# Static engine order tables of a fused token-mixer, Mamba and mixture-of-experts kernel: units moved a few places

### What is the reference?

```python
h = _L0_tok_ref(x, ...)                    # 8 items, 256 tokens, model width 256: exp-weighted mixing, layer norm
h = jnp.concatenate([h, txt], axis=1)      # 384 tokens an item
h = h + _L0_attn_ref(_layernorm(h), ...)   # Mamba: conv of 4 taps, scan over 16 states, inner width 512
h = h + _L0_ffn_ref(_layernorm(h), ...)    # 2 loops over 8 experts, hidden width 512, top 2 of 4 groups
```

### Which lines change?

START and PERIOD are replaced by tables of the same units in another order, from a search in which the durations were varied at random. Most units move by a few places. No instruction, buffer or wait condition differs. The core of the diff:

```diff
 START = {
     "SP": """
...
-        w1_load.5 x_load+ w1_load.6 w1_load.7 w2_load.0 w2_load.2 w2_load.4 w2_load.6 w1_again.0 w1_again.1
-        c_rows c_load.0 c_load.1 w1_again.2 w1_again.3 c_load.2 c_load.3 w1_again.4 c_load.4 w1_again.5
...
+        w1_load.7 c_rows w2_load.2 w2_load.4 w2_load.6 w2_plain.3 w1_again.0 w1_again.1 w1_again.2 w1_again.3
+        c_load.0 w1_again.4 c_load.1 c_load.2 x_load+ w2_plain.5 c_load.3 w1_again.5 w1_again.6 w2_plain.7
...
     "POOL": """
-        pow1 pow2 beta w1_scale w2_scale w1_low.0 c_times.0 w1_low.1 c_times.1 w1_low.2 c_times.2 w1_low.3
-        c_times.3 w1_low.4 c_times.4 w1_low.5 c_times.5 w1_low.6 c_times.6 w2_low.0 c_times.7 w2_low.2 c_times.8
-        w1_low.7 c_times.9 w2_low.4 w2_low.6 c_times.10 c_times.11 pow1+ pow2+ c_times.12 beta+ c_times.13
-        c_times.14 c_times.15 pow3 pow4 low_h.0.0 low_h.0.1 low_h.2.0
+        pow1 pow2 w1_scale w2_scale w1_low.0 beta w1_low.1 c_times.0 c_times.1 w1_low.2 w1_low.3 c_times.2
+        w1_low.4 c_times.3 c_times.4 w1_low.5 c_times.5 c_times.6 w1_low.6 w2_low.0 w1_low.7 c_times.7 c_times.8
+        c_times.9 c_times.10 c_times.11 pow1+ pow2+ c_times.12 c_times.13 c_times.14 c_times.15 w2_low.2
+        w2_low.4 w2_low.6 pow3 pow4 low_h.0.0 low_h.0.1 beta+ low_h.2.0
...
 PERIOD = {
...
     "PE": """
-        cast.1- down.1.1-- up.3.0-- down.1.2-- widen_z.1- cast.2- down.2.0-- up.3.1-- down.2.1-- widen_z.2-
...
-        down.7.1-- cast.9- down.7.2-- project.1 cast.10- turn_z.1.0-- turn_z.1.1-- turn_z.1.2-- project.2
...
-        turn_z.0.1- turn_z.0.2- delta.3 up.15.1-- down.14.1-- down.14.2-- down.15.0-- down.15.1-- up.0.0-
-        down.15.2-- up.0.1- cast.0 widen_z.0 logits.0- up.1.0- up.1.1- down.0.0- down.0.1- up.2.0- down.0.2-
...
+        down.1.1-- cast.1- down.1.2-- up.3.0-- widen_z.1- down.2.0-- cast.2- up.3.1-- up.4.0-- down.2.1--
...
+        cast.9- down.7.1-- down.7.2-- project.1 turn_z.1.0-- turn_z.1.1-- project.2 turn_z.1.2-- cast.10-
...
+        turn_z.0.2- delta.2 up.15.1-- delta.3 up.0.0- down.14.1-- down.14.2-- down.15.0-- down.15.1-- up.0.1-
+        down.15.2-- up.1.0- widen_z.0 cast.0 logits.0- up.1.1- up.2.0- down.0.0- down.0.1- down.0.2- up.2.1-
...
     "ACT": """
...
-        silu.15.1-- abs.3 high.0- silu.15.2-- silu.15.3-- ex ln silu.0.0- silu.0.1- hi.0.0- y_init silu.0.2-
...
+        silu.15.1-- high.0- silu.15.2-- abs.2 silu.15.3-- silu.0.0- abs.3 ex silu.0.1- ln hi.0.0- silu.0.2-
...
     "DVE": """
...
-        add.6.1-- db.8.0- scan.8.0- db.8.1- add.6.2-- add.7.0-- scan.8.1- db.9.0- add.7.1-- add.7.2-- scan.9.0-
-        tok_kv.0 db.9.1- zn.1.0-- zn.1.1-- zn.1.2-- tok_kv.1 scan.9.1- low.1-- tok_kv.2 db.10.0- shift.1--
...
+        add.6.0-- scan.8.0- db.8.1- add.6.1-- scan.8.1- db.9.0- add.6.2-- add.7.0-- tok_kv.0 add.7.1-- add.7.2--
+        scan.9.0- zn.1.0-- zn.1.1-- tok_kv.1 zn.1.2-- db.9.1- scan.9.1- low.1-- tok_kv.2 db.10.0- shift.1--
```

More of the change, by code:

```diff
@@ L53 @@
     "SP": """
-        w1_load.0 w1_load.1 w1_load.2 w2_plain.1 w2_plain.3 w2_plain.5 w2_plain.7 txt_load+ w1_load.3 w1_load.4
-        w1_load.5 x_load+ w1_load.6 w1_load.7 w2_load.0 w2_load.2 w2_load.4 w2_load.6 w1_again.0 w1_again.1
-        c_rows c_load.0 c_load.1 w1_again.2 w1_again.3 c_load.2 c_load.3 w1_again.4 c_load.4 w1_again.5
-        w1_again.6 c_load.5 w1_again.7 c_load.6 w2_again.0 c_load.7 w2_again.2 c_load.8 c_load.9 c_load.10
-        w2_again.4 w2_again.6 c_load.11 c_load.12 x_load++ c_load.13 c_load.14 c_load.15 c_rows+ c_load.0+
+        w1_load.0 w1_load.1 txt_load+ w1_load.2 w1_load.3 w2_plain.1 w1_load.4 w1_load.5 w1_load.6 w2_load.0
+        w1_load.7 c_rows w2_load.2 w2_load.4 w2_load.6 w2_plain.3 w1_again.0 w1_again.1 w1_again.2 w1_again.3
+        c_load.0 w1_again.4 c_load.1 c_load.2 x_load+ w2_plain.5 c_load.3 w1_again.5 w1_again.6 w2_plain.7
+        c_load.4 w1_again.7 c_load.5 w2_again.0 c_load.6 w2_again.2 c_load.7 c_load.8 c_load.9 c_load.10
+        w2_again.4 c_load.11 c_load.12 c_load.13 c_load.14 w2_again.6 x_load++ c_load.15 c_rows+ c_load.0+
         c_load.1+
@@ L62 @@
         project.0 project.1 project.2 project.3 mix.0 mix.1 turn_mixed mix_out turn_x2.0 turn_x2.1 widen_x.0
[L63 to L70, removed]
+        widen_x.1 widen_x.2 widen_x.3 dbc delta.0 delta.1 delta.2 delta.3 cast.0 widen_z.0 widen_z.1 widen_z.2
+        cast.1 cast.2 y_add.0 y_add.1 cast.3 y_add.2 cast.4 widen_z.3 y_add.3 cast.5 project.0+ y_add.4 cast.6
@@ new lines @@
+        project.1+ cast.7 y_add.5 y_add.6 project.2+ cast.8 y_add.7 cast.9 project.3+ mix.0+ y_add.8 cast.10
+        mix.1+ y_add.9 cast.11 turn_mixed+ mix_out+ y_add.10 cast.12 y_add.11 y_add.12 turn_x2.0+ cast.13
+        cast.14 turn_x2.1+ y_add.13 cast.15 y_add.14 widen_x.0+ widen_x.1+ y_add.15 y_add.16 widen_x.2+
+        widen_x.3+ mamba_out.0 dbc+ mamba_out.1 delta.0+ delta.1+ mamba_out.2 delta.2+ delta.3+ turn_z.0.0
+        turn_z.0.1 turn_z.0.2 up.0.0 logits.0 up.0.1 up.1.0 up.1.1 widen_z.0+ cast.0+ up.2.0 down.0.0 down.0.1
@@ L71 @@
+        up.2.1 down.0.2 down.1.0
     """,
     "ACT": """
[L73 to L80, removed]
+        tok_exp.0 tok_exp.1 tok_exp.2 ew_exp tok_exp.3 ytt x2t.0 x2t.1 tap.0 tap.1 u.0 tap.2 tap.3 u.1 u.2 u.3
@@ new lines @@
+        dt a_prep abs.0 abs.1 abs.2 abs.3 ex ln sz.0 sz.1 decay.0 w1_split.0 decay.1 w1_split.1 y_init decay.2
+        w1_split.2 decay.3 w1_split.3 w1_split.4 sz.2 decay.4 sz.3 decay.5 w1_split.5 tok_exp.0+ decay.6 decay.7
+        w1_split.6 w2_split.0 tok_exp.1+ w1_split.7 decay.8 tok_exp.2+ decay.9 tok_exp.3+ decay.10 w2_split.2
+        decay.11 w2_split.4 ytt+ decay.12 decay.13 decay.14 x2t.0+ decay.15 x2t.1+ tap.0+ tap.1+ w2_split.6
+        tap.2+ u.0+ tap.3+ u.1+ u.2+ u.3+ dt+ abs.0+ abs.1+ abs.2+ abs.3+ ex+ high.0 silu.0.0 silu.0.1 silu.0.2
@@ L81 @@
+        hi.0.0 silu.0.3 silu.1.0 hi.0.1 silu.1.1 silu.1.2 silu.1.3 lg_exp.0 ln+ silu.2.0 silu.2.1 decay.0+
+        silu.2.2 silu.2.3 y_init+ hi.2.0 hi.2.1
     """,
     "DVE": """
-        mask tok_kv.0 tok_kv.1 tok_kv.2 tok_kv.3 pick tok_y.0 tok_y.1 w1_max.0 w1_max.1 w1_max.2 tok_stats
-        tok_norm w1_max.3 tok_x2 w1_max.4 w1_max.5 w1_max.6 w1_max.7 conv.0 conv.1 conv.2 conv.3 w2_max.0
-        w2_max.2 w2_max.4 w1_top bc xb.0 xb.1 xb.2 xb.3 w2_max.6 ope del w1_scale w2_top db.0.0 scan.0.0 db.0.1
@@ L86 @@
[L86 to L94, removed]
+        tok_kv.0 mask tok_kv.1 tok_kv.2 tok_kv.3 tok_y.0 tok_y.1 w1_max.0 w1_max.1 w1_max.2 w1_max.3 tok_stats
@@ new lines @@
+        tok_norm w1_max.4 tok_x2 conv.0 conv.1 w1_max.5 conv.2 conv.3 w1_max.6 pick w2_max.0 w1_max.7 w1_top bc
+        xb.0 w2_max.2 xb.1 xb.2 xb.3 ope w2_max.4 del w1_scale w2_max.6 w2_top db.0.0 scan.0.0 db.0.1 scan.0.1
+        db.1.0 scan.1.0 db.1.1 scan.1.1 db.2.0 w2_scale scan.2.0 db.2.1 scan.2.1 db.3.0 scan.3.0 db.3.1 scan.3.1
+        db.4.0 scan.4.0 db.4.1 scan.4.1 db.5.0 scan.5.0 db.5.1 scan.5.1 tok_kv.0+ db.6.0 scan.6.0 db.6.1
+        scan.6.1 db.7.0 scan.7.0 tok_kv.1+ db.7.1 scan.7.1 db.8.0 scan.8.0 tok_kv.2+ db.8.1 scan.8.1 db.9.0
@@ new lines @@
+        tok_kv.3+ scan.9.0 db.9.1 tok_y.0+ scan.9.1 db.10.0 scan.10.0 db.10.1 tok_y.1+ scan.10.1 db.11.0
+        scan.11.0 db.11.1 scan.11.1 tok_stats+ db.12.0 tok_norm+ scan.12.0 db.12.1 tok_x2+ scan.12.1 db.13.0
+        scan.13.0 db.13.1 scan.13.1 db.14.0 scan.14.0 db.14.1 scan.14.1 db.15.0 scan.15.0 db.15.1 scan.15.1
+        conv.0+ conv.1+ finish.0 finish.1 conv.2+ conv.3+ bc+ out_stats.0 xb.0+ out_stats.1 out_stats.2 xb.1+
+        out_norm zn.0.0 zn.0.1 zn.0.2 xb.2+ xb.3+ low.0 ope+ shift.0 h_scale.0.0 z h_scale.0.1 del+ weigh.0
@@ L95 @@
+        add.0.0 add.0.1 db.0.0+ scan.0.0+ db.0.1+ h_scale.2.0 scan.0.1+
     """,
     "POOL": """
-        pow1 pow2 beta w1_scale w2_scale w1_low.0 c_times.0 w1_low.1 c_times.1 w1_low.2 c_times.2 w1_low.3
-        c_times.3 w1_low.4 c_times.4 w1_low.5 c_times.5 w1_low.6 c_times.6 w2_low.0 c_times.7 w2_low.2 c_times.8
-        w1_low.7 c_times.9 w2_low.4 w2_low.6 c_times.10 c_times.11 pow1+ pow2+ c_times.12 beta+ c_times.13
-        c_times.14 c_times.15 pow3 pow4 low_h.0.0 low_h.0.1 low_h.2.0
+        pow1 pow2 w1_scale w2_scale w1_low.0 beta w1_low.1 c_times.0 c_times.1 w1_low.2 w1_low.3 c_times.2
@@ L104 @@
     "SP": """
-        c_load.2- c_load.3- c_load.4- c_load.5- c_load.6- c_load.7- c_load.8- c_load.9- c_load.10- txt_load
-        c_load.11- c_load.12- x_load+ c_load.13- c_load.14- c_load.15- c_rows c_load.0 c_load.1 store--
+        c_load.2- c_load.3- c_load.4- c_load.5- c_load.6- c_load.7- c_load.8- c_load.9- c_load.10- c_load.11-
+        txt_load c_load.12- c_load.13- c_load.14- c_load.15- x_load+ store-- c_rows c_load.0 c_load.1
     """,
     "PE": """
-        cast.1- down.1.1-- up.3.0-- down.1.2-- widen_z.1- cast.2- down.2.0-- up.3.1-- down.2.1-- widen_z.2-
@@ L110 @@
-        up.4.0-- cast.3- down.2.2-- up.4.1-- down.3.0-- cast.4- down.3.1-- up.5.0-- down.3.2-- widen_z.3-
```

(82 more changed lines are left out.)

### Where does the old version spend its time?

The page is one execution under the profiler, slowest core; times in us unless marked ns, Lnnn a source line. Parts: engine busy times, 40 slices in busy tenths (PEclk is TensorE's granted clock), DMA queues, the critical chain, the costliest instruction groups (busy, mean ns, idle before and its releaser), DMA issues. The chain is left out here.

```text
span 1709.6 us, 24171 instructions
## 1 busy us (share of the span) xinstructions
PE 1531.2 (90%) x8696; PEld 1078.4 (63%) x8696; DVE 1369.0 (80%) x2117; ACT 1097.9 (64%) x1727; POOL 855.6 (50%) x490
## 2 busy tenths in 40 slices
PE   6476789999989999899989999999989999789989
PEld 4243456666766666666766666666766676567767
...
GB/s 271 85 110 55 16 24 139 102 107 21 93 142 77 70 31 128 115 107 21 91 145 81 66 28 134 113 107 21 93 142 74 67 20 136 117 100 10 1 1 10
DMA packets 46148, 139.62 MB, mean 82 GB/s; under 512 B 5690, under 2 KB 26684, under 8 KB 45900
## 3 DMA queue, kind: packets, MB, share of 16 engines
...
## 5 line engine op out<-in xcount | busy, mean ns | idle before, releaser
L440 PE MATMUL YP<-W,HH 128*128 128x256 f16 (+1 forms) x3840 | 628.4, 315 | 7.3 <-POOL HH L1168 5.5
L440 PEld LDWEIGHTS YP<-W,HH 128*128 128x128 f16 (+1 forms) x3840 | 509.5, 135 | 98.1 <-POOL HH L1168 12.0
L440 PE MATMUL HP<-ZNT,W 128*128 128x384 f16 x3072 | 552.6, 332 | 11.4 <-ACT HF L738 9.5
L1129 POOL TENSOR_TENSOR ST<-ST,CB 128x1536 f32<-128x1536 f32 x128 | 449.4, 3511 | 94.9 <-DVE ST L939 94.3
L939 DVE TENSOR_TENSOR_SCAN ST<-DA,MP 128x768 f32<-128x768 f32 x256 | 448.1, 1751 | 19.8 <-ACT DA L712 5.1
L1168 POOL TENSOR_TENSOR HH<-HF,HH 128x768 f16<-128x768 f32 x128 | 218.0, 1730 | 461.1 <-DVE HF L1011 461.1
L440 PEld LDWEIGHTS HP<-ZNT,W 128*128 128x128 f16 x3072 | 301.2, 99 | 227.1 <-issue 29.9
L712 ACT ACTIVATE DA<-DEL,CHAN 128x383 f32<-128x383 f32 x512 | 270.7, 602 | 51.3 <-DVE ST L939 50.5
L926 DVE TENSOR_TENSOR MP<-DU,MP 128x768 f32<-128x768 f32 x256 | 245.1, 957 | 15.6 <-PE MP L440 3.6
L738 ACT ACTIVATE HH<-HP,UNSCALE 128x384 f32<-128x384 f32 x256 | 142.6, 578 | 169.5 <-PE HP L440 88.0
L1058 DVE SCALAR_TENSOR_TENSOR Z<-YP,COMB,Z 128x256 f32<-128x256 f32 x384 | 166.9, 475 | 82.1 <-PE YP L440 81.3
...
## 6 DMA issues: line engine op xcount, KB each, us to landing
...
CB<-rows_c SPq DMA_DIRECT2D x128, 192.0 KB, 3.1
...
```

What stands on the lines that cost most here:

```text
L440: return nc.tensor.matmul(out_, lhsT, rhs, start=(k == 0), stop=(k == n - 1))
L1129: g.tensor_tensor(ST[:, s % RING], ST[:, s % RING], CB[:, n % CBS, :].unsqueeze(1).to_broadcast([P, M, T]), ALU.mult).then_inc(hc_made, 1)
```

### How long did it take before?

| | value |
|---|---|
| median of 3 runs | 1714.91 us (1710.92 to 1716.37) |
| profiled execution's own time | 1711.41 us |
| its span in the trace | 1709.6 us |
| mean granted TensorE clock, share of full | 0.953 |
| TensorE busy | 1531.2 us (90%) |
| VectorE busy | 1369.0 us (80%) |
| ScalarE busy | 1097.9 us (64%) |
| GpSimd busy | 855.6 us (50%) |

### Did it help?

About level: a run takes 0.43% less time than it did.

The kernel after takes 1707.22 us (median of 17 runs, 1703.32 to 1712.31), the kernel before 1714.91 us (17 runs beside them, 1710.92 to 1719.76). The ratio is 0.9957, with a 95% interval of 0.9946 to 0.9968; of 1714.91 us that is 7.4 us faster. The profiled execution after took 1707.22 us, with a span of 1705.4 us. The spans of the two profiled executions differ by 4.2 us only (1709.6 and 1705.4), so the traces show a little less than the medians.

What follows compares the result with a forecast made beforehand. The prediction took TensorE to bound the steady part, and the scan of item 0 on VectorE to pace the start. Its terms summed as 1714.9 - 8 + 2 = 1709 us, range 1694 to 1728 us.

Steps and rivals of the forecast that it cites:

- the steady period gains and the start loses: Whole run: six full periods and a partial one gain about 8 us, the start loses 2 us.
- the change can only work on the 11.5 us that are left per period: Steady period: TensorE is busy 190.5 of 202 us; with the same instructions, only the remaining 11.5 us can shrink.
- the casts and projections would wait less: Steady period: TensorE loses part of 7.1 us of waits for casts and projections; 1.2 us per period counted.
- perhaps one c_times, 3.5 us: Start: c_load.0 and c_times.0 stand later, costing 3.5 us; moved w2_low units give part back, 2 us lost.
- ScalarE's slack covers the extra table change: Steady period: silu.0.1 between ex and ln adds one table change, 1.28 us a period, which ScalarE's slack covers.
- the slow way that was named: Scan chain stretched every period and start stalled more: about 1729 us; slower by over 0.3% had chance 0.29.
- Later casts that stretch the scan's chain by 1.5 us a period: Steady period, slow case: later casts and adds between db and scan stretch VectorE's scan chain 1.5 us a period.
- A start that loses 4 us more: Start, slow case: the start's loads stall VectorE's scan chain by 4 us more.

### Why was the prediction right, and where its steps missed?

The change reorders fixed engine lists. It was predicted at 1709 us and measured at 1707.22 us against 1714.91 us, ratio 0.9957 (0.9946 to 0.9968). The main cause is the new order of the steady period: with it alone, and the start's lists of before, the kernel took 1691.67 us against 1711.61 us (ratio 0.9880). The new order of the start gave about 13 of these 20 us back: with it alone the kernel took 1731.62 us (ratio 1.0110).

- **That the steady period gains and the start loses was right; both terms were too small.** Predicted were 8 us gained and 2 us lost. Measured were 19.9 us gained by the period's order alone (1711.61 less 1691.67) and 13 to 19 us lost by the start's (ratios 0.9957 over 0.9880, and 1.0110). The net of 6 us forecast and 7.4 us measured is close because the two misses, 12 and 11 to 17 us, nearly cancel: that the sum came so close was luck.

- **The step "the change can only work on the 11.5 us that are left per period" failed.** Idle time of TensorE fell by 1.24 us a period (11.30 to 10.06), about the 1.2 us forecast, but its busy time for the same matmuls fell by 1.85 us too (181.73 to 179.88). Most of that goes with the clock. In one period before, TensorE was busy for 6.93 of the 10 us in which it came to the boundary between the two expert loops, and the granted clock (the column PEclk) of the next 10 us was 0.52, nearly all at the lower level of 1.2 GHz. Before:

```profile
490.00:500.00 10.00, 6.93 (x31) 5.31 (x32) 9.56 (x13) 7.12 (x17) 7.14 (x6) 0.97 0.56 124
500.00:510.00 10.00, 9.38 (x46) 6.50 (x47) 8.62 (x31) 6.37 (x14) 6.42 (x4) 0.52 0.78 166
```

  The same place after, where waiting and slow clock fall into the same 10 us:

```profile
500.00:510.00 10.00, 7.79 (x40) 5.94 (x38) 9.61 (x13) 7.69 (x18) 8.55 (x5) 1.00 0.52 118
510.00:520.00 10.00, 6.76 (x43) 4.55 (x44) 8.54 (x28) 5.71 (x12) 3.87 (x4) 0.66 0.68 144
```

  The matmuls of one projection of the next item ran at this place in 1.49 us before, at the lower clock, and in 0.83 us after, at the full clock. Over the five periods the projections kept TensorE busy for 5.14 us a period before and 4.32 us after. The Mamba projection took 6.38 us and 5.78 us: before, it ran at 5.78 us in three of the five periods, but at 7.08 and 7.46 us in the other two, where the granted clock was 0.66 in the 5 us from its start (963 to 968 and 1349 to 1354 us). These two groups make 1.42 of the 1.85 us. The rest was not separated from the overlap of the modelled ends. Outside of the periods the clock went the other way: it was 0.78 instead of 0.86 in the first 273 us, and over the whole run TensorE was busy as long as before (1531.2 and 1530.6 us).

- **That the casts and projections would wait less was right, that part of it would stay as gain was right, and the reason was incomplete.** 5.3 of 6.5 us a period of these waits went, about 4 us came back as others (5.3 less the 1.24 by which idle time fell): chiefly TensorE waiting for the second loop's normed items (2.4 and 2.2 us a period instead of 0.2 and 0.6). With one cast's wait of 1.75 us taken away alone, 8.6 us of cast waits over five periods went, waits for adds rose by 6.9 us, and the kernel gained nothing (ratio 1.0016, 1.0000 to 1.0032). There, a wait taken out of one list came back at the next meeting of the engines.

- **What the prediction did not name: about three fifths of the period's gain come with one stretch, and probably with the chain that leads out of the scan there.** With the new order only from the second loop's logits to just before the Mamba projection, the cast waits also fell, but the product that gates the scan's sum stood behind a convolution, the projection waited 13.6 us instead of 6.3 in five periods, and the kernel gained nothing (1710.43 us against 1712.48 us, ratio 0.9990, 0.9977 to 1.0004). With the stretch taken on past the projection, the gating product ahead of the last two convolutions and its neighbours in the new order, the wait was 6.6 us and the kernel took 1702.30 us against 1715.54 us (ratio 0.9926): 12.7 of the 20.6 us that the whole new period gains, both by the ratios. That it is the chain is argued from these waits: the neighbours changed with it, and the trace of the shorter stretch is that of its shortest execution, only 0.7 us a period behind the longer one. The rest, which lies in the first loop and around the loop boundary, was not taken apart.

- **One engine's new list does not go with the old lists of the others.** TensorE's new period list among old ones took 1846.38 us against 1711.61 us (ratio 1.0787), VectorE's 1792.03 us (1.0468). The Trainium skill says in "PSUM — Partial Sum Buffer", section "Engine vs sequencer instructions", that the queues of ScalarE, VectorE and GpSimd are strictly first in, first out, and that matmuls start in program order. The trace agrees for ScalarE: with c_times.0 put forward in the start, its decay stood behind a split that waited 5.17 us for a load.

- **The start: "perhaps one c_times, 3.5 us", less what the moved w2_low units give back, was far too small.** The first scan starts at 77.15 instead of 72.5 us: dt comes 2.3 us later (55.97 against 53.70 us), and three reductions of weight maxima instead of one, 1.2 us each, stand between it and the scan. GpSimd's first c_times starts at 90.90 instead of 80.80 us. Its order after (2.12 us is a weight's low half at L1172, 1.80 us is beta at L1122, and the last line is c_times.0 and 1):

```profile
83.86 2.12 POOL L1172 TENSOR_TENSOR W<-HH,W 128x1024 f16<-128x1024 f32 x1 [7.24 <-issue]
85.95 1.80 POOL L1122 TENSOR_TENSOR H<-H,ROW 128x768 f32<-128x768 f32 x1
87.72 2.12 POOL L1172 TENSOR_TENSOR W<-HH,W 128x1024 f16<-128x1024 f32 x1
90.90 6.82 POOL L1129 TENSOR_TENSOR ST<-ST,CB 128x1536 f32<-128x1536 f32 x2 [1.07 <-DMA CB<-rows_c]
```

  That makes scan 3 wait 6.0 us and start 10.4 us late, scan 12 is 18.7 us late, and scan 15 is 11.2 us late, so some is given back. With c_times.0 and its load put forward the kernel took 1704.36 us against 1715.54 us (ratio 0.9931 beside 0.9957), but the wait came back at the next scan, behind a cast and a late load, and at the end of the start only 1.1 us were left of what had been won. So the prediction's term, one c_times held back, does not account for the start's loss. What of the 13 to 19 us the later first scan, the later c_times and the lower clock (0.75 instead of 0.86 from 72 to 190 us) are each worth stays open.

- **The step "ScalarE's slack covers the extra table change" failed at its place.** There are 10 more instructions on ScalarE and 5.0 us more busy time (1097.9 to 1102.9 us), and over the run it is idle for 600 us. But where the second silu of an item now stands between the exponential and the logarithm, ScalarE works without a pause, and TensorE waits for the silu behind them: 0.62 us in every period, where it did not wait before. ScalarE after (L691 is the logarithm), and TensorE right behind it:

```profile
616.90 0.58 ACT L738 ACTIVATE HF<-HP,UNSCALE 128x384 f32<-128x384 f32 x1
617.50 1.28 ACT L691 ACT_TABLE_LOAD   x1
...
621.12 1.28 ACT L738 ACT_TABLE_LOAD   x1
622.42 1.05 ACT L738 ACTIVATE HF<-HP,UNSCALE 128x384 f32<-128x384 f32 x2
```

```profile
623.05 2.12 PE L440 MATMUL HP<-ZNT,W 128*128 128x384 f16 x12 [0.62 <-ACT HF L738]
```

  What this wait costs the kernel was not measured. The Trainium skill gives in "ScalarE: Activation LUTs", section "What ACT_TABLE_LOAD costs", about 1283 ns for the load and a drain of about the same length on top. The trace agrees on the load, 1283 ns, and shows no drain behind it: a load at 71.52 us was followed by its activation at 72.82 us.

- **Of the slow way that was named, one half came.** Later casts that stretch the scan's chain by 1.5 us a period did not: counted from cast 5 (means of items 2 to 6), scan 15 starts at 93.2 us after instead of 95.6 us before. A start that loses 4 us more did, and lost more than that.
